# Delta-rule layers: spare products in three of TensorE's waits, rows cleared first, the second stage's inversion in one piece

**Profiler page.** How to read it: one execution, slowest core, us unless ns; L and a number is a source line. 1 busy time by engine, 2 the same in 40 slices (tenths; PEclk the granted TensorE clock), 3 DMA queues, 4 the chain that set the end, 5 groups by cost and what they waited for, 6 DMA issues and landing times. The chain is left out here.

```text
span 2837.3 us, 42760 instructions
## 1 busy us (share of the span) xinstructions
PE 2342.2 (83%) x15946; PEld 1380.7 (49%) x15946; DVE 1906.5 (67%) x4350; ACT 1232.0 (43%) x2009; POOL 648.4 (23%) x612
## 2 busy tenths in 40 slices
PE   5756888887767999995999999879599999986698
PEld 2232333333233444433777777644377777764443
DVE  2345777778845777766888888722688888871332
ACT  4555666566633222243444444335244444432332
POOL 0003777777720000002122121100222111200000
PEclk9877899899888999997998889889698899987699
DMA  1000000000010000000222222210122222221000
GB/s 36 0 10 1 0 0 1 0 1 0 1 45 0 0 1 0 0 28 23 51 52 46 46 46 46 46 27 1 28 52 46 46 46 46 49 43 29 0 0 30
DMA packets 280815, 65.81 MB, mean 23 GB/s; under 512 B 272970, under 2 KB 274467, under 8 KB 280227
## 3 DMA queue, kind: packets, MB, share of 16 engines
q1 hardware_dynamic: 280610, 63.09, 11.1%
HBM read 44.20 MB, written 18.86 MB: 22 GB/s over the span
## 5 line engine op out<-in xcount | busy, mean ns | idle before, releaser
L1002 POOL TENSOR_TENSOR ma_hc<-ma_state,ma_c 128x508 f32<-128x508 f32 x256 | 297.6, 1188 | 220.0 <-DVE ma_state L1102 139.6
L2185 DVE TENSOR_TENSOR fw_lane_x<-fw_lane_x,fw_lane_p 128x126 f32<-128x126 f32 (+22 forms) x992 | 298.8, 301 | 25.7
L2192 DVE TENSOR_TENSOR fw_lane_p<-fw_lane_a,fw_lane_x 128x126 f32<-128x126 f32 (+22 forms) x992 | 272.0, 274 | 33.2 <-DMA fw_lane_a<-fw_a_dram 7.7
L847 PE MATMUL ma_ps_y<-ma_hc,const 128*128 128x508 f32 x480 | 227.5, 605 | 0.1
L1207 ACT ACTIVATE ex_sig<-ex_gate,ex_gate_scaled 128x508 f32<-128x508 f32 x128 | 87.6, 684 | 275.2 <-PE ex_gate L1177 275.2
L1102 DVE TENSOR_TENSOR_SCAN ma_state<-ma_da,ma_ps_dbx 128x510 f32<-128x510 f32 x176 | 203.6, 1197 | 0.4
L2036 ACT ACTIVATE fw_u_new<-fw_p 64x512 f32<-64x512 f32 x128 | 75.7, 591 | 215.1 <-PE fw_p L1891 176.4
L1767 PE MATMUL fw_p<-fw_w,xn 128*127 128x512 f32 (+1 forms) x384 | 142.4, 516 | 30.6 <-POOL fw_x_t L1714 21.0
L1089 DVE TENSOR_TENSOR ma_ps_dbx<-ma_ps_b,ma_dtx 128x508 f32<-128x508 f32 x176 | 112.4, 684 | 71.9 <-PE ma_ps_b L821 71.4
L1710 POOL MEMSET fw_k_rows<- 128x512 f32 x4 | 2.1, 526 | 667.7 <-POOLq L81 667.7
L1726 POOL TENSOR_TENSOR fw_kb_first<-fw_k_rows,fw_kb_scale 127x512 f32<-127x512 f32 x32 | 33.4, 1043 | 500.2 <-DVE fw_kb_scale L2143 500.2
(11 more groups left out here) (319 smaller groups left out, 5146.8 us busy)
## 6 DMA issues: line engine op xcount, KB each, us to landing
fw_lane_a<-fw_a_dram SPq DMA_DIRECT2D x64, 256.0 KB, 3.7
fw_a_dram<-fw_a_t SPq DMA_DIRECT2D x128, 64.0 KB, 1.9
fw_x_dram<-fw_lane_x SPq DMA_DIRECT2D x64, 128.0 KB, 2.9
fw_x_rows<-fw_x_dram SPq DMA_DIRECT2D x128, 64.0 KB, 2.1
fw_x_t<-fw_x_dram SPq DMA_DIRECT2D x128, 64.0 KB, 2.1
x_in<-in_x SPq DMA_DIRECT2D x4, 512.0 KB
ex_gate_up<-in_gate_up SPq DMA_DIRECT2D x1, 2048.0 KB
out<-h SPq DMA_DIRECT2D x1, 2032.0 KB, 6.2
```

What stands on the lines that cost most here:

```text
L847: pe.matmul(y_sum[h][:, 0:W2], k.ident, hc[(2 * n + h) % 8][:, :], start=False, stop=n == DS - 1).then_inc(s["y_add"], 2 if n - 1 in PAIRE ...
L1002: pool.tensor_tensor(two(hc[m % 8][:, :]), state[m % 4][:, :, 1:L + 1], two(c_kept[n % 4][:, :]), ALU.mult).then_inc(s["hc"], 1)
L2185: dve.tensor_tensor(below, below, p, ALU.add).then_inc(inverted[j], 1)
L2192: dve.tensor_tensor(p, lane_a[1 - par][:, j:j + 1, j + 1:BLOCK].to_broadcast(shape), lane_x[1 - par][:, 0:shape[1], j:j + 1].to_broadcast( ...
```

**Old kernel.**

| what | value |
|---|---|
| median of 3 runs | 2841.8 us |
| profiled execution | 2839.13 us, span 2837.3 us |
| mean granted TensorE clock | 0.887 of full speed |
| busy: PE, DVE, ACT, POOL | 2342.2, 1906.5, 1232.0, 648.4 us |
| delta-rule layers, first clearing to end, about | 1287 to 1890 and 1991 to 2600 us |
| PE's wait for `kb_first` (turn of kb) | 35.0 us in 31 waits |
| PE's wait before `below_blocks` (shown as "issue") | 39.5 us in 32 waits |
| PE's wait before `corner_blocks`, ended by DVE | 18.6 us in 25 waits |
| first layer: first clearing starts; first `kb_first` product starts on POOL | 1287.10; 1300.70 us |
| first layer, DVE: first maximum of stage 0; first maximum of stage 1 | 1296.32; 1315.18 us |
| first layer, DVE: last reciprocal of stage 0; first mask of stage 1 | 1307.88; 1344.34 us |
| DVE idle for the first `lane_a` to land, stage 1 | 2.95 us |
| DVE busy in the inversion's half steps, both layers | 298.8 + 272.0 us in 32 inversions |

**Computes.**

```python
def delta_rule(q, k, v, beta):
    def step(W, inp):
        qt, kt, vt, bt = inp
        wk = jnp.einsum('bhde,bhe->bhd', W, kt)
        v_new = bt * (vt - wk)
        W = W + jnp.einsum('bhd,bhe->bhde', v_new, kt)
        out = jnp.einsum('bhde,bhe->bhd', W, qt)
        return (W, out)
    ...

def fast_ff(x, ln_g, ln_b, slow_w, out_w):
    h = layer_norm(x, ln_g, ln_b)
    qkvb = jnp.einsum('sbi,oi->sbo', h, slow_w).reshape(slen, bsz, H, 3 * D + 1)
    q, k, v, beta = jnp.split(qkvb, [D, 2 * D, 3 * D], axis=-1)
    q = jax.nn.softmax(q, axis=-1)
    k = jax.nn.softmax(k, axis=-1)
    beta = jax.nn.sigmoid(beta)
    attn = delta_rule(q, k, v, beta)
    ...
```

**Change tried.** A helper `spare` multiplies chunk 0 of a sequence by the first n columns of the projection weights into a PSUM bank that the next real product overwrites; nobody reads its result. It is issued before three waits of each stage: 128 columns before the turn of kb for chunk 0, 128 before `below_blocks`, 256 before `corner_blocks` (there only in stages that prepare). GpSimd clears `k_rows` and `q_rows` first and signals them by themselves; VectorE starts on that signal, and TensorE waits for the rest of the clearing only before its first turn. In stage 1 VectorE does the whole preparation of k and q, then the 62 half steps together, then the masks of QK.

```diff
-            for u in chunks:
-                for t in (k_rows[u], q_rows[u], rhs[u]):
-                    pool.memset(t[:, :, :], 0.0)
-            for t in (*kb_first, kb_last):
+            for t in (*k_rows, *q_rows):
+                ins = pool.memset(t[:, :, :], 0.0)
+            ins.then_inc(cleared, 1)
+            for t in (*kb_first, kb_last, *rhs):
                 pool.memset(t[:, :, :], 0.0)
             pool.memset(state[:, :, :, :], 0.0)
             pool.memset(x_t[:, :, :, :, :], 0.0).then_inc(cleared, 1)
-            pool.wait_ge(cleared, 1)
+            pool.wait_ge(cleared, 2)
...
             pe.wait_ge(loaded, n_loaded)
-            pe.wait_ge(cleared, 1)
...
+                def spare(bk, n):
+
+                    pe.matmul(bank[0:C, bk, 0:n], chunk_of(min(b, B - 1), 0), w[:, 0:n], start=True, stop=True)
+
                 def turn(name, u, src, bk, ready, free, count):
...
                     pe.wait_ge(s[free], count)
+                    if name == "kb" and u == 0:
+                        pe.wait_ge(cleared, 2)
+                        spare(bk, 128)
                     pe.wait_ge(s[ready], c + u + 1)
...
                     settle()
+                    pe.wait_ge(s["out_t"], outputs_before)
+                    spare(BELOW, 128)
                     pe.wait_ge(s["x_turned"], batches)
-                    pe.wait_ge(s["out_t"], outputs_before)
...
                     settle()
+                    if prepares:
+                        pe.wait_ge(s["shift_k"], c + 2)
+                        spare(TURN_K[1], 256)
                     pe.wait_ge(s["below"], batches)
...
+                if b == 1:
+                    for u in chunks:
+                        maximum("k", u)
+                        shift("k", u)
...
+                    scale_kb(0)
+                    shift("q", 0)
+                    sums("k", 1)
+                    inverse_sums("k", 1)
+                    maximum("q", 1)
+                    scale_kb(1)
+                    shift("q", 1)
+                    sums("q", 0)
+                    inverse_sums("q", 0)
+                    sums("q", 1)
+                    inverse_sums("q", 1)
+                    go_on(0, 2 * BLOCK - 2)
+                    for u in chunks:
+                        mask_qk(u, 0)
+                        mask_qk(u, 1)
+                    return
```

More of the change, by code:

```diff
@@ L2194, in go_on @@
                             .then_inc(product[j], 1)
+                if b == 1:
+                    for u in chunks:
+                        maximum("k", u)
+                        shift("k", u)
+                    dve.wait_ge(s["beta_exp"], b + 1)
+                    dve.tensor_scalar(beta[:, :, :, :], beta[:, :, :, :], 1.0, None, ALU.add)\
+                        .then_inc(s["beta_one"], 1)
+                    sums("k", 0)
+                    dve.wait_ge(s["beta_one"], b + 1)
+                    dve.reciprocal(beta[:, :, :, :], beta[:, :, :, :]).then_inc(s["beta"], 1)
+                    inverse_sums("k", 0)
+                    maximum("q", 0)
+                    scale_kb(0)
[14 more added lines that the diff above has]
+                    return
                 maximum("k", 0)
```

**Effect.** Run time went down by 1.2%.

The changed kernel took 2804.58 us (median of 4 runs, 2800.59 to 2805.41) beside 2840.11 us for the kernel before in the same runs: ratio 0.9876, 95% interval 0.9861 to 0.9891, about 35 us less. The forecast was 2799 us, range 2782 to 2829.

A forecast was written before the change was run, and what follows sets the result against it. The prediction took a delta-rule stage to be bound by TensorE's fixed order together with VectorE. Stages 35 us, clearing 13, less 2 for the inversion, made 46 us, or 2796; allowing for missed clocks it said 2799 us, range 2782 to 2829.

The forecast's parts named there:

- the price of the clock: Ordinary delta-rule stage: a full clock gives back 1.4 us, 32.68 instead of 34.08, not half of the slow stretch.
- the spares themselves cost next to nothing: TensorE's three waits per stage: spares add about 0.26, 0.26 and 0.51 us, nearly all hidden in the waits.
- 35 us from the stages: Full stages of both layers: 22 x 1.4 us, and some 4 us from the half-slow ones, make 35 us.
- the 22 of 28: Full stages: about 22 of 28 run at granted clock 0.90, the rest partly or wholly above.
- the sum of 46 us: Whole kernel: 35 + 13 - 2 = 46 us saved, or 2796 us.
- stages that miss the clock: A few stages will not hold the full clock, so the forecast was 2799 us instead of 2796.
- 11 us from the starts: Starts of both layers: 13 us gained by the clearing, 2 us lost by the inversion in one piece.
- the term for the clearing: Each layer's start: work begins about 7 us earlier, kb meets GpSimd's clearing; about 6.5 us gained per layer, 13 together.
- The loss of 2 us by the inversion in one piece: Second stage: lost overlap puts the masks some 2 us later, a wait shrinks; 1 us lost per layer, 2 together.
- The feared end, slower: Clock falls anyway, half-speed spares cost up to 1.7 us in 28 stages: about 2878 us; chance of slower 0.04.

**Why the prediction was right.**

**The main cause.** The kernel became 35 us shorter (ratio 0.9876, interval 0.9861 to 0.9891) mostly because spare products in TensorE's waits about the block products keep its granted clock at 1.00. With the three spares alone the kernel took 2814.86 us instead of 2837.82, 23 us less; with all of the change but the spares it took 2827.44 us, 10 us less. With spares cut to 8 columns, at the same places, it took 2830.56 us. The granted clock of the stages shows the same. Mean granted clock of the 24 stages 3 to 14, in how many stages:

| kernel | 1.00 | 0.95 | 0.90 or less |
|---|---|---|---|
| before | 3 | 3 | 18 |
| the change | 23 | 0 | 1 |
| the spares alone | 23 | 0 | 1 |
| the change without spares | 2 | 3 | 19 |
| the change with spares of 8 columns | 3 | 4 | 17 |
| the change without the 256-column spare | 9 | 13 | 2 |

So it is the work that the spares give TensorE, not the added instruction, its weight load or the order of the waits. The Trainium skill says in "TensorE: Matmul & The Clock Gate", section "Part 1: The HAM clock gate": "the default state is throttled, and activity releases the throttle"; this case's trace agrees, 0.90 to 1.00 in the ordinary stage.

**Right: the price of the clock, read from a stage that already had it.** The prediction took 1.4 us a stage from the one stage before the change that ran wholly at 1.00 (32.68 us; an ordinary one took 34.08). The trace has two more such stages, of 32.64 us each, and after the change an ordinary stage takes 32.76 us. That is within 0.1 us of a full-clock stage without spares, so the spares themselves cost next to nothing, as was predicted: they hide in the waits. A reckoning by the clock alone would have been far off: the window at 0.90 holds 0.10 x 34 / 0.5 = 6.8 us at half clock, so 3.4 us to win by that estimate, and 1.3 were won. The Trainium skill's sum in "TensorE: Matmul & The Clock Gate", section "HAM oscillation — how this bites in real kernels", counts the throttled time by the lost share of the clock, which gives that estimate of 3.4 us here; the measured stage decides.

**Where the other 2 us of a stage went.** About half of them were never there to win. TensorE was busy for 31.73 us in the ordinary stage before and 29.34 us in the full-clock one, 2.4 us less and not 3.4: at half clock the 64 block products took 1.92 us instead of 1.20, and a turn 1.11 instead of 0.66, 1.6 to 1.7 times as long and not twice. The other 1.0 us became waits: TensorE was idle for 2.35 us in the ordinary stage and 3.34 us in the full-clock one. Two waits of that full-clock stage before the change (start us, us, engine, line, operation, idle before and what ended it):

```profile
1391.50 1.30 PE L1852 MATMUL fw_p<-fw_x_t,fw_below 32*32 32x32 f32 x64 [0.86 <-DVE r L2174]
...
1396.93 1.11 PE L1879 MATMUL fw_p<-fw_u_new,fw_a_t 64*64 64x64 f32 x16 [0.52 <-issue]
```

In the ordinary stage the first of them is 0.46 us, and the second isn't there. What makes TensorE wait isn't VectorE's own work: with VectorE's transpose of the returned inverse moved behind two operations that fill its 1.1 us wait for the DMA, the kernel was no faster (2809.12 us, stages of 32.9 us). VectorE's wait for the DMA fell from 13.7 us to 0.2 in about twelve stages, and its wait for the part of the right-hand side that TensorE makes rose from 4.0 to 18.1. What fits is the loop from the inversion's end through DRAM, the transpose and TensorE's block products to that part of the right-hand side and back to the inversion. That this loop has no shorter link was argued from these waits and not tried link by link.

**Mis-sized: 35 us from the stages.** The prediction counted 28 stages. Stages 3 to 14 of both layers, 24 of them, gave 12.56 + 10.54 = 23.1 us; their share of the 35 would be 30. The count of slow stages wasn't the fault: 18 of the 24 ran at 0.90, close to the 22 of 28 that it assumed. One stage after the change lost its clock all the same and took 36.91 us, 4.2 more than its neighbours; the remaining 2.7 us weren't taken apart. The other four of the 28 added nothing of this kind. Stage 2 of each layer became shorter without the spares as well. What stage 15 won was lost again in the stage behind it, where nothing is prepared any more: counted from one first block product to the next, stage 15 became 1.57 and 0.63 us shorter in the two layers, and the one behind it 1.01 and 0.83 us longer, at a granted clock of 0.69 instead of 0.75. So the sum of 46 us was about 10 too high, of which 3 had been set aside for stages that miss the clock, and the range was wide enough to hold the result.

**Right in size, but not in its parts: 11 us from the starts.** The prediction took 13 us for the clearing and gave back 2 for the second stage's inversion. To the start of stage 3 the layers became 5.49 and 7.32 us shorter, 12.8 together; with everything but the spares that stretch was 11.9 us shorter and the kernel 10. So the term for the clearing came out, though the first kb product of a layer gained 5.8 us and not 6.5 (it starts 7.77 us after the first clearing instead of 13.60). The loss of 2 us by the inversion in one piece didn't come: with the order interleaved again, that stretch takes 174.2 us in the two layers together instead of 174.3, and the kernel 2804.14 us instead of 2804.58. In the first layer's stage 1 the inversion in one piece does cost 1.6 us (31.53 to 33.15), but it saves as much in stage 2: there VectorE stands 2.34 us for the inverse to come back from DRAM with the interleaved order, and not at all with the inversion in one piece.

**Not foreseen: what is given back later.** From stage 15 of the first layer to its end, and again in the feed-forward block behind it, 1.8 us were lost in the profiled execution. At the end of the layer part of it is the slower stage just told of; in the eight kernels profiled that stretch took 106.7 to 109.4 us in the first layer and 110.6 to 114.7 in the second, so not much can be read from one execution. For the feed-forward block the clock shows it. First window of that feed-forward block in the kernel before:

```profile
1894.50:1906.50 12.00, 9.76 (x18) 3.66 (x18) 2.16 (x4) 7.45 (x11) 0.00 (x0) 0.86 0.27 88
```

and after:

```profile
1878.70:1890.91 12.21, 10.41 (x14) 3.82 (x15) 1.23 (x2) 5.57 (x8) 0.00 (x0) 0.58 0.25 86
```

The granted clock is the number before the last two: the same code runs its first 12 us at 0.58 instead of 0.86. That doesn't hang on the spares' work: of the eight kernels profiled, four took 95.95 us for this block and began it at 0.86, among them two with spares (the transpose later; no 256-column spare), and four took 97.8 us and began it at 0.57, among them the one with spares of 8 columns. It goes with the clock that the end of the layer leaves (0.86 over the last 12 us in the long case, 1.00 in the short one); why the end leaves one or the other stays open.

**The feared end, slower, didn't come.** It needed a clock that falls in spite of the spares. What spares cost where they hold no clock was seen only for those of 8 columns, with which the kernel took 3 us more than with none, within the intervals; full spares at half clock were not tried.

**What to carry to other kernels.**

Where short waits let TensorE's clock fall in every round of a pipeline, spare products into a bank that is free anyway can buy back the stretch behind the waits; here spares of 8 columns did nothing and those of 128 and 256 did, and leaving out the one of 256 gave back about 9 us. Price such a change by a round that already ran at full clock, if the trace has one, and not by half of the slow stretch: here 1.3 us of 3.4 came through, because work at half clock didn't take twice as long and part of the rest turned into waits. An order that made one engine ready earlier was worth nothing here, where it then waited for the same DMA.

**What the runs showed of the hardware beside that.**

A late transfer can cost the clock. Timeline of the kernel after in the one stage that took 36.91 us, DVE and PE:

```profile
2430.41 0.39 PE L1784 MATMUL fw_p<-fw_w,xn 128*127 128x128 f32 x2
2431.89 0.71 DVE L2169 STREAM_TRANSPOSE fw_x_turned<-fw_x_rows 128x512 f32<-128x512 f32 x1 [2.55 <-DMA fw_x_rows<-fw_x_dram]
2432.66 1.92 PE L1843 MATMUL fw_p<-fw_x_turned,fw_a_t 32*32 32x32 f32 x64 [1.86 <-DVE fw_x_turned L2169]
2434.50 1.11 PE L1796 MATMUL fw_p<-const,fw_k_rows 128*128 128x128 f32 x4
```

The inverse's way out and the start of its way back lay 5.04 us apart (2423.27 to 2428.31) where 3.53 is usual (1573.45 to 1576.98). TensorE's wait behind the spare grew to 1.86 us, the clock fell, and the 1.5 us of delay became 4.2. That doesn't happen each time: with the spares alone a wait of 1.73 us at the same place, behind a way of 5.02 us, left the clock at 1.00, and that stage took 34.11 us. Why a transfer is late stays open; the kernel before has such a stage too, of 35.27 us, with 5.01 us between the two.

GpSimd's clearing holds up a tiny VectorE operation. Timeline of the kernel after at the second layer's start:

```profile
1981.55 1.80 POOL L1714 MEMSET fw_x_t<- 128x2048 f32 x1
1981.72 1.66 DVE L2245 TENSOR_SCALAR fw_beta<-fw_beta 127x16 f32<-127x16 f32 x1
1981.80 1.58 DVE L2141 TENSOR_REDUCE fw_total_k<-fw_k_rows 127x8 f32<-127x512 f32 x1
1984.18 1.04 POOL L1726 TENSOR_TENSOR fw_kb_first<-fw_k_rows,fw_kb_scale 127x512 f32<-127x512 f32 x1 [0.82 <-DVE fw_kb_scale L2153]
```

The addition on 16 columns took 1.66 us, to the end of the clearing at 1983.35; before the change, when the clearing was over by then, it took 0.16. The first layer shows the same 1.66 us. VectorE's maxima and subtractions beside the earlier clearings took 0.69 us, as always. The addition stands at the head of the chain to the scale of kb, and GpSimd then stood idle for 0.82 us until that scale came: that covers what the start of the first kb product lacked, 5.8 us gained a layer and not 6.5. The Trainium skill, "SBUF — State Buffer", section "SBUF: two separate sides", calls the port pair that the two engines share "an exclusive lock, not a bandwidth split"; the trace agrees in that the addition ends within 0.03 us of the clearing. That the port is the reason was not tried by a run.
